# A gated attention block on one core: the short matmuls of a step in one group, and first projections between x's transposes

## The edit

In every step but the draining ones, TensorE does the transposes of v and the sum of values after the projection of z, ahead of the scores; the transposes of q and k open the next step. ScalarE's copy of v out of its bank and its square of the output move behind its eviction of z. In the prologue the projections are placed earlier: q in thirds behind blocks 4, 5 and 6, then a and b, k, a and b, a and b in halves behind blocks 7 to 14, where before q began behind block 7. ScalarE's two evictions of a and b move with them.

```diff
--- before.py
+++ after.py
@@ -526,9 +526,10 @@
                     n = "qkv"[b // 3]
                     act.wait_ge(raw_in[n], 16)
                     nc.scalar.activation(w_hi[n][:, :, :], raw[n][:, :, :], ACT.Copy).then_inc(whi_done[n], 1)
-                if b == 3 * BC:
+                if b == 2 * BC + 1:
                     ab_out(0)
-            ab_out(1)
+                if b == 3 * BC + 2:
+                    ab_out(1)
             act.wait_ge(small_in, 16 * 5)
             act.wait_ge(cleared, 5)
 
@@ -565,6 +566,18 @@
             ab_out(3)
             act.wait_ge(raw_in["z"], 16)
             nc.scalar.activation(w_hi["z"][:, :, :], raw["z"][:, :, :], ACT.Copy).then_inc(whi_done["z"], 1)
+
+            def copy_v(g1, c):
+                wait(act, turned_v, c)
+                wait(act, out_done, c - 3)
+                nc.scalar.activation(v_tok[:, g1 * BC:(g1 + 1) * BC, :],
+                                     bank_tqv[:, :].rearrange("p (b d) -> p b d", b=BC),
+                                     ACT.Copy).then_inc(v_tok_done, 1)
+
+            def square_out(c):
+                wait(act, out_done, c - 2)
+                wait(act, sq_added, 16 * (c - 3))
+                nc.scalar.activation(out_sq[:, :], bank_out[:, :], ACT.Square).then_inc(out_sq_done, 1)
 
             def step(h, g):
                 c = h * G + g
@@ -582,13 +595,8 @@
                 if front and not is_start(h, g):
                     silu_and_tap("q", bank_qv, h, g, c)
                     silu_and_tap("k", bank_kz, h, g, c)
-                if at := back(h, g, 1):
-                    g1 = at[1]
-                    wait(act, turned_v, c)
-                    wait(act, out_done, c - 3)
-                    nc.scalar.activation(v_tok[:, g1 * BC:(g1 + 1) * BC, :],
-                                         bank_tqv[:, :].rearrange("p (b d) -> p b d", b=BC),
-                                         ACT.Copy).then_inc(v_tok_done, 1)
+                if back(h, g, 1) and not front:
+                    copy_v(back(h, g, 1)[1], c)
                 if g == 3 and not is_last(h):
                     split_hi("q", h + 1, c)
                 if front:
@@ -596,10 +604,8 @@
                 if g == 3 and not is_last(h):
                     split_hi("k", h + 1, c)
                     split_hi("v", h + 1, c)
-                if back(h, g, 3):
-                    wait(act, out_done, c - 2)
-                    wait(act, sq_added, 16 * (c - 3))
-                    nc.scalar.activation(out_sq[:, :], bank_out[:, :], ACT.Square).then_inc(out_sq_done, 1)
+                if back(h, g, 3) and not front:
+                    square_out(c)
                 if is_start(h, g - 1):
                     for i in range(2):
                         part = gate0[:, i * HALF_NB:(i + 1) * HALF_NB, :]
@@ -611,6 +617,10 @@
                     wait(act, o_done, c - 3)
                     bank = bank_qv if is_tail(h, g, 1) else bank_kz
                     nc.scalar.activation(z_act[:, g2 % 2, :], bank[:, :], ACT.Silu).then_inc(z_done, 1)
+                if back(h, g, 1) and front:
+                    copy_v(back(h, g, 1)[1], c)
+                if back(h, g, 3) and front:
+                    square_out(c)
                 if g == 1 and front and not (isinstance(h, int) and h == 0):
                     split_hi("z", h, c - 2)
 
@@ -784,20 +794,34 @@
                     last.then_inc(proj_done[n], 1)
 
             pe.wait_ge(const_in, 16)
+            def first_q(terms):
+                if terms[0] == 0:
+                    pe.wait_ge(hi_done, BC)
+                    pe.wait_ge(whi_done["q"], 1)
+                elif terms[0] == KT:
+                    pe.wait_ge(wlo_done["q"], 1)
+                else:
+                    pe.wait_ge(lo_done, BC)
+                for i in terms:
+                    w, part = ((w_hi, x_hi), (w_lo, x_hi), (w_hi, x_lo))[i // KT]
+                    last = nc.tensor.matmul(bank_qv[:, :], w["q"][:, i % KT, :], part[:, i % KT, cols(0)],
+                                            start=(i == 0), stop=(i == TERMS - 1))
+                if terms[-1] == TERMS - 1:
+                    last.then_inc(proj_done["q"], 1)
+
+            early, late = range(TERMS // 2), range(TERMS // 2, TERMS)
             for b in range(NB):
                 turn_x(b)
-                half = range((b + 1) % 2 * TERMS // 2, ((b + 1) % 2 + 1) * TERMS // 2)
-                at = (b + 1) // 2
-                if at == BC:
-                    pe.wait_ge(lo_done, BC)
-                    project("q", bank_qv, 0, 0, 0, half)
-                elif at == BC + 1:
-                    project_ab(0, half)
-                elif at == BC + 2:
-                    project("k", bank_kz, 0, 0, 0, half)
-                elif at == BC + 3:
-                    project_ab(1, half)
-            project_ab(2)
+                if BC <= b < BC + 3:
+                    first_q(range((b - BC) * KT, (b - BC + 1) * KT))
+                elif b in (BC + 3, BC + 4):
+                    project_ab(0, early if b == BC + 3 else late)
+                elif b in (BC + 5, BC + 6):
+                    project("k", bank_kz, 0, 0, 0, early if b == BC + 5 else late)
+                elif b in (BC + 7, BC + 8):
+                    project_ab(1, early if b == BC + 7 else late)
+                elif b in (BC + 9, BC + 10):
+                    project_ab(2, early if b == BC + 9 else late)
             project_ab(3)
             pe.wait_ge(cleared, 5)
 
@@ -854,8 +878,6 @@
                 if front and not is_start(h, g):
                     wait(pe, z_done, c - 2)
                     project("k", bank_kz, h, g, c)
-                if at1 and front:
-                    turn_v(at1[1], c)
                 if front:
                     wait(pe, silu_done["q"], 2 * c + 2)
                     project("v", bank_qv, h, g, c)
@@ -865,16 +887,16 @@
                         last = nc.tensor.transpose(bank_ab[:, b * AB:(b + 1) * AB], ab_t[:, b * P:(b + 1) * P],
                                                    ident[0:AB, 0:AB])
                     last.then_inc(ab_turned, 1)
-                if at3 and front:
-                    sum_values(at3[1], c)
                 if at2 and not is_tail(h, g, 1):
                     if front:
                         wait(pe, silu_done["k"], 2 * c + 2)
                     else:
                         wait(pe, z_done, c - 2)
                     project("z", bank_kz, at2[0], at2[1], c - 2)
-                if at1 and not front:
+                if at1:
                     turn_v(at1[1], c)
+                if at3 and front:
+                    sum_values(at3[1], c)
                 if is_tail(h, g, 0):
                     wait(pe, silu_done["v"], 2 * c)
                     project("z", bank_qv, h - 1, G - 1, c - 1)
```

## The computation

```
xn = layernorm(x)
q = conv4(silu(xn @ Wq)); k = conv4(silu(xn @ Wk)); v = conv4(silu(xn @ Wv))   # causal, by channel
z = xn @ Wz; a = xn @ Wa; b = xn @ Wb
q, k = rope(q), rope(k), each divided by its norm per head
for s in range(4):                                   # lag s
    attn = sum(q * lag(k, s)) * scale; gate = sigmoid(lag(a, s) * b)
    out += attn * gate * lag(v, s)
out = rmsnorm(out) * norm_w * silu(z)
s = out @ Wout                                       # 2048 x 512
g = silu((relu((xn @ sign(up).T) * up_scale) @ sign(down).T) * down_scale * output_scale)
return x + s * g
```

## Baseline

| | before |
|---|---|
| time of the profiled execution | 1395.03 us |
| its span | 1393.2 us |
| TensorE busy | 1363.9 us (98%) |
| VectorE busy | 1002.9 us (72%) |
| ScalarE busy | 733.3 us (53%) |
| GpSimd busy | 456.1 us (33%) |
| TensorE busy from 10 to 20 us | 5.58 us |
| TensorE busy from 20 to 30 us | 9.35 us |
| TensorE busy from 30 to 40 us | 10.00 us |
| ScalarE's eviction of z (L613), 64 times | 597 ns each |

### Its profile

One profiled execution on the slowest core, in us unless ns is written; L12 is line 12 of the kernel. 1 busy time (PEld: TensorE's weight loads), 2 busy tenths in 40 slices (PEclk: granted clock), 3 DMA queues, 4 the chain that ended last, 5 costly groups with the idle time before them and its releaser, 6 DMA issues. The chain is left out here.

```text
span 1393.2 us, 23144 instructions
## 1 busy us (share of the span) xinstructions
PE 1363.9 (98%) x6920; PEld 1152.7 (83%) x6920; DVE 1002.9 (72%) x1405; ACT 733.3 (53%) x2145; POOL 456.1 (33%) x567
## 2 busy tenths in 40 slices
PE   6999999999999999999999999996999999999998
PEld 4788888888888888888888888886888888888886
DVE  7899999989999899999999999983122323234443
ACT  5656665656656666566655665652554444432221
POOL 6144463544535444455444454542000000000001
PEclk9999999999999999999999999997899999999999
DMA  8233434333344334343443434333421101165454
GB/s 284 61 86 85 100 78 114 86 90 92 86 105 99 83 88 106 87 102 77 105 100 84 99 70 114 70 78 76 159 91 53 46 23 46 31 189 182 132 171 158
DMA packets 123420, 138.81 MB, mean 100 GB/s; under 512 B 30705, under 2 KB 67569, under 8 KB 123121
## 3 DMA queue, kind: packets, MB, share of 16 engines
q1 hardware_dynamic: 114160, 121.48, 31.0%
q0 software_dynamic: 9216, 16.78, 7.0%
HBM read 62.58 MB, written 25.30 MB: 63 GB/s over the span
## 5 line engine op out<-in xcount | busy, mean ns | idle before, releaser
L661 DVE SCALAR_TENSOR_TENSOR y_v<-u_v,cw_v,y_v 128x512 f32<-128x512 f32 x192 | 170.9, 890 | 6.9
L661 DVE SCALAR_TENSOR_TENSOR y_k<-u_k,cw_k,y_k 128x512 f32<-128x512 f32 x192 | 158.6, 826 | 23.9 <-ACT y_k L559 17.1
L579 ACT ACTIVATE bank<-bank 128x128 f32<-128x128 f32 x512 | 133.9, 262 | 67.2 <-PE bank L839 67.2
L1142 DVE TENSOR_TENSOR hid_lo<-relu,hid_hi 128x512 fp32r<-128x512 f32 x64 | 44.3, 692 | 173.3 <-ACT hid_hi L1088 173.3
L661 DVE SCALAR_TENSOR_TENSOR y_q<-u_q,cw_q,y_q 128x512 f32<-128x512 f32 x192 | 143.8, 749 | 32.0 <-ACT y_q L559 24.5
L1060 POOL TENSOR_TENSOR g_buf<-g_buf,up_raw 128x512 f32<-128x512 f32 x3 | 3.8, 1280 | 403.7 <-DVE g_buf L1163 403.7
L452 POOL TENSOR_TENSOR rnorm<-norms,neg_half 128x8 f32<-128x8 f32 x64 | 114.6, 1790 | 9.9 <-POOL norms L448 8.9
L1183 DVE TENSOR_TENSOR hid_lo<-o_raw,hid_hi 128x512 fp32r<-128x512 f32 x64 | 44.3, 692 | 101.4 <-ACT hid_hi L1108 101.4
L470 POOL TENSOR_TENSOR rq_win<-rq_win,const 128x32 f32<-128x32 f32 x64 | 38.4, 600 | 238.1 <-DMA rq_win<-rq_scratch 238.1
L1084 ACT ACTIVATE relu<-bank,us_sb 128x512 f32<-128x512 f32 x64 | 44.1, 690 | 122.1 <-PE bank L1223 122.1
L1108 ACT ACTIVATE hid_hi<-o_raw 128x512 fp32r<-128x512 f32 x64 | 40.5, 633 | 121.9 <-PE bank L1253 119.2
(11 more groups left out here) (165 smaller groups left out, 3562.2 us busy)
## 6 DMA issues: line engine op xcount, KB each, us to landing
swapped_q<-y_q SPq DMA_DIRECT2D x128, 128.0 KB, 2.3
swapped_k<-y_k SPq DMA_DIRECT2D x128, 128.0 KB, 2.3
sq_sum<-out_sq POOLq DMA_DIRECT2D x64, 256.0 KB, 3.4
o_scratch<-o_buf SPq DMA_DIRECT2D x64, 256.0 KB, 2.6
o_raw<-o_scratch SPq DMA_DIRECT2D x64, 256.0 KB, 3.2
raw_q<-in_wq SPq DMA_DIRECT2D x16, 256.0 KB, 3.1
raw_k<-in_wk SPq DMA_DIRECT2D x16, 256.0 KB, 3.6
raw_v<-in_wv SPq DMA_DIRECT2D x16, 256.0 KB, 4.4
```

Source lines behind the costliest of these rows:

```text
L579: last = nc.scalar.activation(block_of, block_of, ACT.Square, accum_out=norms[:, g1 % 2, i * BC + b:i * BC + b + 1])
L661: nc.vector.scalar_tensor_tensor(y[n][:, g % 2, :], u[n][:, g % 2, i:i + CH], cw[n][:, bass.ds(h * TAPS + i, 1)], y[n][:, g % 2, :], ALU.m ...
L1142: nc.vector.tensor_tensor(hid_lo[:, j % 2, :], relu[:, j % 2, :], hid_hi[:, j % 2, :].bitcast(fp32), ALU.subtract).then_inc(hid_lo_done, 1)
```

## Forecast, written ahead of the run

TensorE was taken to bound the attention steps, busy for all of the 100 us stretch. Sum: 1394.8 - 12.3 (returns) - 0.5 (prologue) = 1382.0 us, range 1378.5 to 1388.0.

## Measured

About level: a run takes 0.19% less time than it did.

The kernel after takes 1392.41 us (median of 20 runs, 1390.6 to 1393.51), against 1394.86 us before in the same comparison: 0.9981 of it, 95% interval 0.9974 to 0.9988. That is 2.4 us less, where the prediction had 12.8 us less, and the time lies above its range.

The account below looks back on a forecast made before the run.

Parts of the forecast that it names:

- TensorE bounds the steps: Attention steps: TensorE is busy for all of the 100 us stretch, so shortening its stream shortens the kernel without new waits.
- VectorE, forecast to rise towards 94%: Attention steps: VectorE's busy share rises towards 94%, still below TensorE.
- each return costs about 0.11 us: Regular steps: going from short to long matmuls costs about 0.11 us; two fewer save 0.23 us in each of 61 steps.
- The tenth taken off for a seam: Joined short groups in the steps: a tenth of the saving comes back, leaving 12 us of about 14 us.
- the wait on the copy of v: Steps, after z: TensorE has some 2.3 us of short work, ScalarE needs about 1.5 us, so a new wait looks unlikely.
- The strongest other way: Each step: late v copy and output square on ScalarE hold TensorE about 0.3 us, giving 1401 us; slower had chance 0.05.
- The prologue: Before the steps: earlier q matmuls fill TensorE's gaps, worth 0 to 2 us, 0.5 us in the sum.
- the limit in the normalization: Prologue: normalization on VectorE still sets when the last blocks can be turned, so the gain is only 0 to 2 us.

## Review

### Why the prediction was wrong

**The main cause.** The change takes two returns from short to long matmuls out of each regular step, and a return costs 0.04 us, not the 0.11 us that the start distances seemed to show. The measured step went from 14.292 to 14.210 us, 4.9 us over sixty steps. 4.4 us of this was lost again in the first steps, and the earlier projections in the prologue added 1.3 us; hence 2.4 us in all, 1394.86 to 1392.41 us. Of the 10.4 us by which the time missed the predicted 1382.0 us, 7.4 us are the price of the returns (12.3 us forecast, 4.9 measured) and 4.4 us are the loss in the first steps; the prologue gave 0.8 us more than its 0.5.

**What was right: TensorE bounds the steps, and no wait repeats.** From 400 to 500 us TensorE is busy for all 100 us before and after, and the 3.11 us in step 1 are its only wait between 43 and 935 us. ScalarE's later copy of v does not hold a regular step. VectorE, forecast to rise towards 94%, is busy for 92 to 94 us of each 100 us from 100 to 900 us.

**The step that failed: "each return costs about 0.11 us", 12.3 us in the sum.** The prediction compared four long matmuls behind long ones (0.90 us to the next start) with four behind short ones (1.01 us), and took the difference for a cost. But 0.08 us of it belongs to the short group ahead. Four transposes of v took 0.36 us with a long matmul behind them and 0.44 us with a short one; the eight matmuls of the sum took 0.90 and 0.98 us. The start of the first long matmul is recorded 28 ns after that of the last short one, though two short ones start 109 ns apart. The prediction counted only one side of the seam. With the sum of values moved alone, one return fewer, the step became 0.040 us shorter (14.292 to 14.252 us) and the kernel took 1392.33 us. By 0.11 us it would have taken about 1388 us. That a return costs something was right, and the term was 2.5 times too large, 12.3 us for 4.9 us. The tenth taken off for a seam between joined short groups had nothing to stand for: they join without one. (A tenth off its 14 us would also have been 12.8 us and not 12.3; it decides nothing.)

**What was missed: step 1.** The prediction considered the wait on the copy of v for a regular step, where TensorE projects z in between and has 2.3 us of short work afterwards, and it took that for every step. Step 1 projects no z, and in ScalarE's queue the copy now comes behind the tanh of the gates, which waits for VectorE. TensorE stood still for 3.11 us, and soon after ran eight matmuls at 1.2 GHz, 3.48 us in place of 1.93 us. Less a wait of 0.28 us that went away, that made 4.4 us. With the old order in step 1 alone, and all else as changed, the kernel took 1388.57 us, 3.8 us less than the changed kernel by the medians and 4.5 us less by the profiled executions, and the wait and the slow matmuls were gone. The strongest other way that the prediction named, this same wait at 0.3 us in each step, occurred once and was ten times as long. It was expected for another reason, a copy that comes late in every step. The run does not tell how much of the wait is the tanh's and how much the missing projection's, since it moved both the transposes and the copy.

The Trainium skill (Perfetto Trace Analysis, "Tensor Engine Instruction (MATMUL, LD_WEIGHTS)") states that ScalarE works through its queue strictly in order. The trace agrees: the copy, whose input was ready at about 59 us, started at 61.54 us, right behind the tanh.

**The prologue** was put at 0.5 us, within 0 to 2 us. With it alone, the rest as before, the kernel took 1393.04 us against 1394.64, and step 1 started 1.54 us earlier; nothing took that back later. Placing q over 6 us earlier bought no more, in good part because two later projections of a and b then waited for 0.68 and 1.46 us, each until 0.1 us after VectorE had written the low part of the last block of x that it reads. The prediction looked for the limit in the normalization, ahead of the last transposes. Those did not wait; the low part, made behind them, did limit, on VectorE as well.

**The sum, mended**, from the traces: 1394.9 - 1.3 (prologue) - 4.9 (regular steps) + 4.4 (steps 1 and 2) = 1393.1 us. The time measured is 0.7 us less. About 0.3 us of that comes behind the attention, in the first matmuls of the feed-forward: there the slow clock ended after less work in the profiled execution of the changed kernel, and its lead grew from 1.75 to 2.09 us. With it the sum is 1392.8 us; the profiled execution took 1392.92 us and the median of 20 was 1392.41 us.

**Left open:** why the first ten long matmuls behind a short group come up to 8 ns further apart than the later ones, and whether the first of them really starts within the short group's last one or is only recorded so. The cost is the same either way, and no run here tells them apart. Also open is how far the slow clock behind the wait differs from execution to execution. With the new order in the steps but the old prologue, four of ten executions took 1392.06 to 1392.43 us and six 1394.29 to 1395.16 us, and only one of the six was traced.

### What to carry to other kernels

Before two start distances are compared, check who owns the seam: add the group ahead and the group behind, and compare that sum with one where the neighbours are of the same kind. A cost that appears on one side only, and is missing on the other, is no cost.

A reordering must be checked in every step that differs from the regular one, above all the first ones, where a projection that used to fill the time is absent and one-time work stands in another engine's queue. One wait of 3.1 us in one step of 64, with the slow clock behind it, cost 4.4 us, where the other steps gained 4.9 us.

### What the runs showed of the hardware that was not expected

- The recorded start of a long matmul behind a short one comes 28 ns after the start of the short one, and the next long start 315 ns later, where short ones stand 109 ns and long ones 227 ns apart. The two sums agree to 7 ns; only the split between the groups differs.
- Joined short groups have no seam between them: the last of the four transposes of v to the first matmul of the sum is 109 ns, from the sum to the scores 112 ns, from the scores to the transposes of q 112 ns.
- Behind the single wait of 3.11 us TensorE ran at 1.2 GHz, with no other wait from 43 to 935 us: eight matmuls took 3.48 us and not 1.93 us, and the granted clock of the stretch from 60 to 70 us was 0.83. It did not do so at once: the eight short transposes in between took 0.85 us, against 0.79 us in a usual step. In the kernel with only the order in the steps changed, the transposes behind the wait were slow as well (four of them 0.91 us, 63.36 to 64.27, against 0.43 us), and steps 1 and 2 lost 5.5 us and not 4.4 us.
